# Landmark attention and routed experts: where values are weighed, how expert rows are carried, and parts of 8, 48 and 8 tiles

## The chip, the cores and the metric

The program runs on one core of one Trainium2 chip. The metric is device microseconds (us) of one execution. Engines: TensorE (PE; its weight loads are PEld), VectorE (DVE), ScalarE (ACT), GpSimd (POOL) and SyncE (SP), which issues most transfers. PEq, ACTq and so on are an engine's queue of instructions, register work included. All arithmetic is in fp32.

## The reference

Four layers, each on a layer norm without parameters, are added to x of shape (4, 2048, 256): landmark attention, an FFN in fp4, a state space layer and a mixture of experts.

```python
x = x + _L0_attn_ref(_layernorm(x, axis=-1), ...)
x = x + _L0_ffn_ref(_layernorm(x, axis=-1), ...)
x = x + _L1_attn_ref(_layernorm(x, axis=-1), ...)
x = x + _L1_ffn_ref(_layernorm(x, axis=-1), ...)
```

The change touches the end of the first and the whole of the last:

```python
attn1 = softmax(sim1)             # sim1: queries against 64 landmarks, 16 heads
out = attn1 @ (attn2_inv @ (attn3 @ v))
out = out @ Wout + bout
...
probs = jax.nn.softmax(gating, axis=-1)          # 8 experts
topk_w, sel = jax.lax.top_k(probs, 2)
h = jnp.einsum('td,eid->tei', x, w1)             # 2 * 512 wide
y = h[..., INTER:] * silu(h[..., :INTER])
out = jnp.einsum('tei,ehi,te->th', y, w2, combine)
```

## The kernel before

x stays in SBUF as 64 tiles of 128 tokens by 256. The stages run one after the other, with a barrier of all engines between blocks. Within a block every engine has its own program in the order in which it is written, and waits on semaphores.

**Attention, last loop.** For each of 4 batches, 16 tiles go through a software pipeline. A stage with lag k handles tile (step - k) in a step. VectorE does, in this order: weigh (lag 3, L507: output values by inverse sums, into `aoT`), centre (lag 0: the maximum over 1024 columns at L498, the subtraction at L500), update (lag 4: x += product at L514, layer norm statistics at L516). ScalarE: copies of the turned weights (`e1T`, lag 1, L618), the exponential (lag 0, L612), the inverse of the sums as a logarithm and an exponential (`rd`, lag 2, L625 and L627). TensorE: similar (lag 0, L817), turn_e1 (lag 1, L829, waits for the exponential), output (lag 4, L851, the product of `aoT` and `Wout`), attend (lag 2, L843, waits for `e1T` and for `aoT` of the tile before). The weigh step waits for `rd` of its tile. `link` puts a semaphore wait right behind an instruction; CHAIN counts these.

**Experts.** After routing on VectorE, the tiles are dealt with in three parts (`PART_TILES`: 16, 32 and 16 tiles). The rows of a part are grouped by expert in DRAM (`rows_in`), each expert's group padded to full slots of 128 rows; a part has 2 * tiles + 8 slots (40, 72 and 40, so 152). For each tile, a 128x256 normalised copy of x (`xr`) is made (L2119), and two indirect DMAs on GpSimd's queue (L2126) scatter it to the rows `pos` gives. Part 0 has a block of its own ahead of the slot loop; its normalising is VectorE's. Parts 1 and 2 are normalised and scattered by GpSimd while the slots of the parts before are computed.

The slot loop: SyncE loads a slot of rows into `xi` four slots ahead (L2195), TensorE turns it (L2234), ScalarE copies it to `xT` (L2271), TensorE multiplies with `w1` of the slot's expert (L2243; the expert's number is loaded into a register from `te` at L2238), ScalarE takes the silu (L2276), VectorE multiplies (L2291), TensorE turns (L2252), VectorE copies (L2296), TensorE multiplies with `w2` (L2260, register load at L2256), ScalarE copies to `yo` (L2281), SyncE stores it to `rows_out` (L2199). TensorE's order in step n: first product of slot n, turning of y of n-1, turning of x of n+1, second product of n-2.

Once a part's slots are stored, GpSimd fetches each tile's two rows per token back (`ya`, L2135), weighs them (L2184) and adds them to x (L2187), for parts 0 and 1 while the loop runs. For the last part, a third block does this: 32 fetches on GpSimd, and weigh-and-add in one instruction on VectorE (L2312). Four tiles at a time go out.

## Time and profile before

| | us |
|---|---|
| median of 3 runs | 3391.05 |
| lowest to highest | 3389.92 to 3392.19 |
| the profiled execution, its own time | 3390.4 |
| its span | 3388.6 |
| TensorE busy in the span | 2766.8 (82%) |
| VectorE busy | 1693.8 (50%) |
| ScalarE busy | 1018.5 (30%) |
| GpSimd busy | 991.8 (29%) |
| mean granted TensorE clock | 0.893 of full speed |

The stages by time from the span's start: load to 31 us; attention to about 1040; FFN to about 1725; state space to about 2310; experts to the end, with the slot loop from 2449 to 3339. Busy time is not the limit by itself: TensorE's share is an average over stages, some of which wait for other engines. So each edit is read in its own stage, in the timeline, and by what ends an engine's idle time there.

### The profile page before, as it was taken

What the parts mean: (1) busy time and instruction counts of PE and PEld (TensorE: products, weight loads), DVE (VectorE), ACT (ScalarE), POOL (GpSimd) and SP (SyncE); (2) the same over time, 40 slices, a digit from 0 to 9 for tenths busy, and PEclk for the clock granted to TensorE, in tenths of its full rate; (3) what the DMA queues carried; (4) which work ended last, traced back from release to release, by engine and by line L of the source; (5) the groups of instructions that cost most, each with busy time, mean ns of one, the idle gap of its engine ahead of it and who ended that gap; (6) DMA issues with size and microseconds to landing.
All of it is one profiled execution on the core that took longest, in us unless ns stands there. A gap on an engine that the chain in (4) does not pass through costs nothing. (4 is left out here: it accounts for less than half of the span.)

```text
span 3388.6 us, 53216 instructions
## 1 busy us (share of the span) xinstructions
PE 2766.8 (82%) x17900; PEld 1863.4 (55%) x17901; DVE 1693.8 (50%) x2840; ACT 1018.5 (30%) x2311; POOL 991.8 (29%) x1049
## 2 busy tenths in 40 slices
PE   4888978978972899999958677766099999999994
PEld 2665665655652566666634335745066666666662
DVE  4565465465467888888745453356322222222222
ACT  2343353453452222222213235632022222222220
POOL 1001001001002455545512232232475180001885
PEclk9899899899896999999968886568599999999997
DMA  3000000000002400000000000025132131111333
GB/s 116 2 2 2 2 2 1 2 2 1 2 2 88 174 1 0 0 0 0 1 15 31 25 37 7 0 71 180 65 128 101 56 104 51 45 45 58 104 111 101
DMA packets 89607, 147.02 MB, mean 43 GB/s; under 512 B 12824, under 2 KB 67736, under 8 KB 89240
## 3 DMA queue, kind: packets, MB, share of 16 engines
q1 hardware_dynamic: 75400, 104.63, 9.2%
q0 software_dynamic: 14016, 39.86, 3.6%
q8 instruction: 117, 1.92, 0.2%
q14 instruction: 74, 0.61, 0.1%
HBM read 71.05 MB, written 73.40 MB: 43 GB/s over the span
## 5 line engine op out<-in xcount | busy, mean ns | idle before, releaser
L2243 PE MATMUL moe_ps<-moe_w,moe_xT 128*128 x1216 | 549.4, 595 | 1.7 <-ACT moe_xT L2271 1.7
L2291 DVE TENSOR_TENSOR moe_y<-moe_sg,moe_ps 128x512 f32<-128x512 f32 x152 | 104.5, 688 | 704.7 <-PE moe_ps L2243 669.4
L2243 PEld LDWEIGHTS moe_ps<-moe_w,moe_xT 128*128 128x128 f32 x1216 | 231.9, 191 | 229.7 <-issue 222.1
L1177 PE MATMUL ffn_ps_gu<-ffn_w_gu_T,ffn_xqT 128*128 128x352 f32 x1024 | 324.3, 470 | 5.0 <-DVE ffn_h L1142 4.5
L2260 PE MATMUL moe_ps<-moe_w,moe_yT 128*128 x1216 | 287.5, 380 | 0.0
L2135 POOL DMA_INDIRECT moe_ya<-rows_out,moe_pos x128 | 124.9, 976 | 469.1 <-issue 341.8
L334 POOL TENSOR_TENSOR x<-x,att_bo 128x256 f32 x64 | 46.2, 757 | 734.0 <-DVE att_xn L353 734.0
L1177 PEld LDWEIGHTS ffn_ps_gu<-ffn_w_gu_T,ffn_xqT 128*128 128x128 f32 x1024 | 191.6, 192 | 122.8 <-issue 26.8
L1198 PE MATMUL ffn_ps_y<-ffn_w_d_T,ffn_hqT 128*128 128x256 f32 (+1 forms) x768 | 195.3, 396 | 51.2 <-ACT ffn_hqT L1066 50.0
L2260 PEld LDWEIGHTS moe_ps<-moe_w,moe_yT 128*128 128x128 f32 x1216 | 219.4, 190 | 23.5
L1085 POOL TENSOR_TENSOR ffn_ah<-ffn_ah,ffn_mh 128x704 f32<-128x704 f32 x64 | 108.5, 1695 | 296.3 <-DVE ffn_ah L895 296.3
L1198 PEld LDWEIGHTS ffn_ps_y<-ffn_w_d_T,ffn_hqT 128*128 128x128 f32 (+1 forms) x768 | 135.2, 189 | 100.9 <-ACT ffn_hqT L1066 66.6
L1056 ACT ACTIVATE ffn_sg<-ffn_ps_gu 128x704 f32<-128x704 f32 x64 | 48.7, 760 | 470.0 <-PE ffn_ps_gu L1177 470.0
L2126 POOL DMA_INDIRECT rows_in<-moe_xr,moe_pos x128 | 125.8, 983 | 121.0 <-DVE moe_xr L2119 83.6
L2271 ACT COPY moe_xT<-moe_ps 128x256 f32<-128x256 f32 x152 | 56.6, 372 | 346.1 <-PE moe_ps L2234 346.1
L2276 ACT ACTIVATE moe_sg<-moe_ps 128x512 f32<-128x512 f32 x152 | 90.7, 597 | 204.9 <-PE moe_ps L2243 204.9
L1750 PE MATMUL ssm_ps<-ssm_sq,ssm_average 128*128 128x64 f32 x304 | 100.8, 436 | 36.4 <-ACT ssm_sq L1723 36.1
L2281 ACT COPY moe_yo<-moe_ps 128x256 f32<-128x256 f32 x152 | 56.6, 372 | 213.6 <-PE moe_ps L2260 213.6
L2252 PEld LDWEIGHTS moe_ps<-ident,moe_y 128*128 128x128 f32 x608 | 75.9, 140 | 79.8 <-issue 79.7
L650 PE MATMUL att_ps<-att_xnT,att_wqkv 128*128 128x512 f32 x256 | 118.9, 622 | 0.0
L1088 POOL TENSOR_TENSOR ffn_hq<-ffn_ah,ffn_s_h 128x704 f32<-128x704 f32 x64 | 116.8, 1825 | 6.0 <-POOL ffn_ah L1085 1.9
L567 ACT ACTIVATE att_e<-att_ps,att_nm 128x512 f32<-128x512 f32 x128 | 87.1, 686 | 76.3 <-DVE att_nm L392 76.3
(348 smaller groups left out, 5357.3 us busy)
## 6 DMA issues: line engine op xcount, KB each, us to landing
rows_in<-ffn_zeros SPq DMA_DIRECT2D x38, 512.0 KB, 5.9
moe_xi<-rows_in SPq DMA_DIRECT2D x152, 128.0 KB, 2.1
rows_out<-moe_yo SPq DMA_DIRECT2D x152, 128.0 KB
x<-in_hidden SPq DMA_DIRECT2D x8, 1024.0 KB, 12.0
gate_scratch<-ssm_gate SPq DMA_DIRECT2D x16, 512.0 KB, 2.6
ssm_gin<-gate_scratch SPq DMA_DIRECT2D x16, 512.0 KB, 4.0
moe_w<-in_w1T SPq DMA_DIRECT2D x2, 4096.0 KB, 19.4
out<-x POOLq DMA_DIRECT2D x12, 512.0 KB, 3.6
```

The source lines that it names most:

```text
L650: ins = pe.matmul(ps[:, 2 + m, :], wqkv[:, k, m * P:(m + 1) * P], xnT[:, g % 2, k, :], start=(k == 0), stop=(k == KD - 1))
L1085: pool.tensor_tensor(ah[:, slot, :], ah[:, slot, :], mh[:, slot, :], ALU.subtract).then_inc(s["gh"], 1)
L1088: pool.tensor_tensor(blocks_x(hq[:, slot, :]), blocks_x(ah[:, slot, :]), s_h[:, slot, :, None].broadcast_to((P, FB, FP4_BLOCK)), ALU.mult) ...
L1177: ins = pe.matmul(ps_gu[:, n, 0:FF_HALF], xqT[:, slot, k * P:(k + 1) * P], w_gu_T[:, k, n * FF_HALF:(n + 1) * FF_HALF], start=(k == 0), st ...
L1198: ins = pe.matmul(ps_y[:, 0:D], hqT[0:w, slot, k * P:(k + 1) * P], w_d_T[0:w, k, :], start=(k == 0), stop=(k == KF - 1))
L1750: pe.matmul(ps[:, 5 + h, 0:CHUNKS], average[:], sq[:, h, :], start=True, stop=True).then_inc(vs[h], 1)
L2126: pool.indirect_dma_start(out=rows_in[part_of(i)], out_offset=bass.IndirectOffsetOnAxis(ap=pos[:, n, i:i + 1], axis=0), in_=xr[:, i % SC, ...
L2135: pool.indirect_dma_start(out=ya[:, i % SC, n, :], out_offset=None, in_=rows_out[part_of(i)], in_offset=bass.IndirectOffsetOnAxis(ap=pos[: ...
L2243: ins = pe.matmul(ps[:, 1 + 2 * slot + half, :], xT4[:, slot, k * P:(k + 1) * P], w1[:, k, bass.ds(expert * (2 * INTER) + half * INTER, IN ...
L2260: ins = pe.matmul(ps[:, 6 + slot, 0:D], yT[:, slot, k * P:(k + 1) * P], w2[:, k, bass.ds(expert * D, D)], start=(k == 0), stop=(k == KI - 1))
L2276: act.activation(sg[:, slot, :], ps[:, 1 + 2 * slot, :], ACT.Silu).then_inc(s["sg"], 1)
L2291: dve.tensor_tensor(y[:, slot, :], sg[:, slot, :], ps[:, 2 + 2 * slot, :], ALU.mult).then_inc(s["y"], 1)
```

## The change

**Attention.** VectorE's weigh of tile t-3 moves from ahead of the maximum of tile t to between the maximum and the subtraction; the maximum gets a semaphore of its own (`mx`), so its `link` goes (CHAIN 40 to 24). TensorE's output product moves ahead of turn_e1.

```diff
-                        link(dve.tensor_reduce(top, sim, X_AXIS, ALU.max))
+                        dve.tensor_reduce(top, sim, X_AXIS, ALU.max).then_inc(s["mx"], 1)
+                        if t >= 3:
+                            weigh(t - 3)
+                        need(dve, s["mx"], b, 16, t + 1)
...
-                    steps_of([(0, similar), (1, turn_e1), (4, output), (2, attend)])
+                    steps_of([(0, similar), (4, output), (1, turn_e1), (2, attend)])
```

VectorE's queue in the steady part of the last attention loop, before (`att_aoT` is written by weigh, `att_mx1` by the maximum, `att_e13` by the subtraction):

```order
L507 TENSOR_TENSOR att_aoT<-att_ps,att_rd 128x256
L498 TENSOR_REDUCE att_mx1<-att_ps 128x16
L107 REGISTER_ALU
L500 TENSOR_TENSOR att_e13<-att_ps,att_mx1 128x1024
L514 TENSOR_TENSOR x<-x,att_ps 128x256
L516 ISA
L516 BN_STATS stats<-x 128x6
```

and now:

```order
L502 TENSOR_REDUCE att_mx1<-att_ps 128x16
L514 TENSOR_TENSOR att_aoT<-att_ps,att_rd 128x256
L507 TENSOR_TENSOR att_e13<-att_ps,att_mx1 128x1024
L521 TENSOR_TENSOR x<-x,att_ps 128x256
L523 ISA
L523 BN_STATS stats<-x 128x6
```

The weigh row stands between the maximum and the subtraction instead of ahead of both, and one register row is gone. On TensorE, in one step before:

```order
L817 MATMUL att_ps<-att_klm,att_qT 128x128 x8
L829 MATMUL att_ps<-ident,att_e13 128x128 x8
L851 MATMUL att_ps<-att_wout,att_aoT 128x256 x2
L843 MATMUL att_ps<-att_e1T,att_w2 32x128 x8
L843 MATMUL att_ps<-att_e1T,att_head_ones 32x128 x8
```

and now:

```order
L830 MATMUL att_ps<-att_klm,att_qT 128x128 x8
L864 MATMUL att_ps<-att_wout,att_aoT 128x256 x2
L842 MATMUL att_ps<-ident,att_e13 128x128 x8
L856 MATMUL att_ps<-att_e1T,att_w2 32x128 x8
L856 MATMUL att_ps<-att_e1T,att_head_ones 32x128 x8
```

The output product (out of `att_wout`) stands ahead of the turning of `att_e13`.

**Rows that carry more.** A row of x in SBUF becomes 266 wide: 256 values, the token's layer norm scale and shift, and its 8 expert probabilities. So the scatter takes the row as it is; `xr` and its normalising go. VectorE normalises a slot after its load (`arrive`, lag -2), with each row's own scale and shift. ScalarE loads the slot's expert number, copies the column of that expert's probability to `wrow`, and then scales `yo` by it. What is fetched back is thus only added. Every other reader of x now finds the rows of a tile 1064 bytes apart from the next tile's, where it was 1024.

**Parts.** 8, 48 and 8 tiles, with 2 * tiles + 7 slots: 23, 103 and 23, so 149. Tiles of part 0 are added on GpSimd in pairs. Those of parts 1 and 2 are fetched in pairs by GpSimd (`fetch_pair`, four buffers) and added by VectorE (`add_pair`, lag 5), the first 23 of 28 pairs in the slots of the last part, 5 after the loop. The third block is gone. SyncE sends the output.

```diff
-PART_TILES = (TILES // 4, TILES // 2, TILES // 4)
+PART_TILES = (TILES // 8, TILES - TILES // 4, TILES // 8)
...
-PART_SLOTS = tuple(2 * tiles + EXPERTS for tiles in PART_TILES)
+PART_SLOTS = tuple(2 * tiles + EXPERTS - 1 for tiles in PART_TILES)
...
+        def scatter_part(pool, part):
+            for i in tiles_of(part):
+                for n in range(2):
+                    pool.indirect_dma_start(
+                        out=rows_in[part], out_offset=bass.IndirectOffsetOnAxis(ap=pos[:, n, i:i + 1], axis=0),
+                        in_=sh.rows[:, i, :], in_offset=None).then_inc(s["scattered"], 16)
+            pool.wait_ge(s["scattered"], 32 * (PART_FIRST[part] + PART_TILES[part]))
...
+        def add_pair(eng, pair, u):
+            eng.wait_ge(fetched[u], 16 * (pair - (u - PHASE) % 4) + 64)
+            for n in range(2):
+                for e in range(2):
+                    i = PAIR_TILE + 2 * pair + e
+                    ins = eng.tensor_tensor(sh.x[:, i, :], sh.x[:, i, :], ya[:, u, e, n, :], ALU.add)
+                ins.then_inc(s["fin"], 1)
...
+                    for pair in range(LATE_PAIRS):
+                        if 2 * pair == PART_TILES[1]:
+                            stored(2)
+                        at_least(pool, s["fin"], 2 * (pair - 3))
+                        fetch_pair(pool, PAIR_TILE + 2 * pair, (pair + PHASE) % 4, fetched[(pair + PHASE) % 4])
...
-                        pe.wait_ge(load_sems[u], (n - u) * 4 + 16)
+                        pe.wait_ge(s["xa"], n + 1)
...
+                        expert = act.value_load(te[0:1, bass.ds(n, 1)], min_val=0, max_val=E8 - 1)
+                        at_least(act, s["yo"], n - 3)
+                        act.copy(wrow[:, u:u + 1], xi[:, u, bass.ds(expert + ROW_PROBS, 1)]).then_inc(s["ww"], 1)
                         act.copy(xT4[:, slot, :], ps[:, 0, 0:D]).then_inc(s["xt4"], 1)
...
-                        act.copy(yo[:, slot, :], ps[:, 6 + slot, 0:D]).then_inc(s["yo"], 1)
+                        act.wait_ge(s["ww"], n + 1)
+                        act.activation(yo[:, slot, :], ps[:, 6 + slot, 0:D], ACT.Copy, scale=wrow[:, u:u + 1]).then_inc(s["yo"], 1)
...
+                    def arrive(n, slot, u, part, place):
+                        dve.wait_ge(load_sems[u], (n - u) * 4 + 16)
+                        dve.tensor_scalar(xi[:, u, 0:D], xi[:, u, 0:D], xi[:, u, ROW_SCALE:ROW_SCALE + 1],
+                                          xi[:, u, ROW_SHIFT:ROW_SHIFT + 1], ALU.mult, ALU.add).then_inc(s["xa"], 1)
```

ScalarE's queue in the slot loop, before, three rows a slot (`moe_sg` is the silu):

```order
L2271 COPY moe_xT4<-moe_ps 128x256
L2281 COPY moe_yo<-moe_ps 128x256
L2276 ACTIVATE moe_sg<-moe_ps 128x512
L2271 COPY moe_xT4<-moe_ps 128x256
L2281 COPY moe_yo<-moe_ps 128x256
```

and now (ISA rows are register work):

```order
L2292 TENSOR_LOAD moe_te
L2292 ISA x2
L2294 ISA
L2294 COPY moe_wrow<-moe_xi 128x1
L2295 COPY moe_xT4<-moe_ps 128x256
L2306 ACTIVATE moe_yo<-moe_ps,moe_wrow 128x256
L2300 ACTIVATE moe_sg<-moe_ps 128x512
```

A register load, its register work and the copy of one column stand between the wait for the turned slot and the copy to `xT4`.

Smaller edits: three copies put probabilities, scale and shift into the rows during routing; the table of experts by slot is worked out part by part; `rows_in` is cleared in the FFN with 1064 bytes a row; two FFN tiles share memory with a tile of its preparation.

## Rows read from the trace of the kernel before

**Rows 1.** Windows: us, each engine's busy us (count), PEclk, DMA share, GB/s.
```profile
203.00:280.00 77.00, 59.67 (x936) 46.38 (x936) 54.20 (x75) 44.32 (x78) 0.00 (x0) 0.94 0.01 2
...
2650.00:2690.00 40.00, 40.00 (x153) 25.19 (x153) 9.02 (x14) 9.39 (x21) 0.00 (x0) 1.00 0.15 44
```

**Rows 2.** Timeline, one attention tile: start, us, engine, line, tiles, [idle before].
```profile
235.03 1.22 DVE L500 TENSOR_TENSOR att_e<-att_ps,att_mx 128x1024 f32<-128x1024 f32 x1
...
236.31 0.73 PE L817 MATMUL att_ps<-att_klm,att_qT 32*128 32x128 f32 x16 [0.60 <-DVE att_e L500]
...
237.40 1.09 PE L829 MATMUL att_ps<-ident,att_e 128*128 128x128 f32 x8 [0.36 <-ACT att_e L612]
...
238.10 0.42 DVE L507 TENSOR_TENSOR att_aoT<-att_ps,att_rd 128x256 f32<-128x256 f32 x1 [0.95 <-ACT att_rd L627]
...
238.44 1.21 DVE L498 TENSOR_REDUCE att_mx<-att_ps 128x16 f32<-128x1024 f32 x1
...
239.69 1.22 DVE L500 TENSOR_TENSOR att_e<-att_ps,att_mx 128x1024 f32<-128x1024 f32 x1
```

**Rows 3.** Waits: waiter, releaser, us in total, times, longest.
```profile
DVE att_aoT L507 <- ACT att_rd L627: 71.1, 64, 2.4
...
PE moe_ps L2234 <- DMA moe_xi<-rows_in: 61.8, 1, 61.8
```

**Rows 4.** Timeline, expert stage: the first part's scatters, then the next block.
```profile
2408.07 0.46 DVE L2119 TENSOR_SCALAR moe_xr<-x,rstd,shift 128x256 f32<-128x256 f32 x1 [2.08 <-DMA rows_in<-moe_xr,moe_pos]
...
2408.20 0.96 POOL L2126 DMA_INDIRECT rows_in<-moe_xr,moe_pos  x1 [0.30 <-issue]
...
2441.08 0.96 POOL L2126 DMA_INDIRECT rows_in<-moe_xr,moe_pos  x1 [0.30 <-DMA rows_in<-moe_xr,moe_pos]
...
2446.94 0.55 POOL L2119 TENSOR_SCALAR moe_xr<-x,rstd,shift 128x256 f32<-128x256 f32 x1 [4.90 <-POOLq L2149]
```

**Rows 5.** Timeline, one expert slot in the steady loop.
```profile
3001.03 0.38 PE L2234 MATMUL moe_ps<-ident,moe_xi 128*128 128x128 f32 x2
...
3001.45 0.37 ACT L2271 COPY moe_xT<-moe_ps 128x256 f32<-128x256 f32 x1 [1.77 <-PE moe_ps L2234]
...
3002.76 0.41 PEld L2243 LDWEIGHTS moe_ps<-moe_w,moe_xT 128*128 128x128 f32 x2
...
3002.98 3.60 PE L2243 MATMUL moe_ps<-moe_w,moe_xT 128*128 x8
...
3008.80 3.60 PE L2243 MATMUL moe_ps<-moe_w,moe_xT 128*128 x8
```

**Rows 6.** Timeline, second expert slot, where TensorE waits for xT.
```profile
2456.44 0.37 ACT L2271 COPY moe_xT<-moe_ps 128x256 f32<-128x256 f32 x1 [1.99 <-PE moe_ps L2234]
...
2456.95 3.70 PE L2243 MATMUL moe_ps<-moe_w,moe_xT 128*128 x8 [0.55 <-ACT moe_xT L2271]
```

**Rows 7.** Source line 2256, a value load on TensorE's queue: ns min/median/max.
```profile
L2256 PEldq FUSED_REGOPS  x216: 42/151/151, 2462.9 to 3335.5; - x108
...
L2256 PEldq TENSOR_LOAD <-moe_te x152: 296/302/909, 2462.5 to 3335.2; - x152
```

**Rows 8.** Source line 1739, the only value load on ScalarE's queue.
```profile
L1739 ACTq TENSOR_LOAD <-ssm_flag x1: 486/486/486, 2251.9 to 2251.9; - x1
```

**Rows 9.** Timeline, ScalarE in the FFN: short copies back to back.
```profile
1403.20 0.27 ACT L1065 COPY ffn_hqT<-ffn_ps_h 128x128 f32<-128x128 f32 x1
1403.35 0.27 ACT L1066 COPY ffn_hqT<-ffn_ps_h 64x128 f32<-64x128 f32 x1
```

**Rows 10.** Timeline, end: last multiply, last fetch, last combine.
```profile
3332.39 0.69 DVE L2291 TENSOR_TENSOR moe_y<-moe_sg,moe_ps 128x512 f32<-128x512 f32 x1 [4.53 <-PE moe_ps L2243]
...
3380.79 0.94 POOL L2135 DMA_INDIRECT moe_ya<-rows_out,moe_pos  x1 [0.30 <-issue]
...
3383.54 1.00 DVE L2312 SCALAR_TENSOR_TENSOR x<-moe_ya,moe_weight,x 128x256 f32<-128x256 f32 x2 [1.47 <-DMA moe_ya<-rows_out,moe_pos]
```

**Rows 11.** Timeline, VectorE, load stage: statistics of one group of eight tiles.
```profile
10.48 2.71 DVE L190 BATCH_NORM_STATS2 stats<-x 128x6 f32<-128x256 f32 x8 [0.29 <-DMA x<-in_hidden]
```

More of the change, by code:

```diff
@@ L518, in update @@
                             ins.then_inc(s["batch"], 1)
-                    steps_of([(3, weigh), (0, centre), (4, update)])
+                    for step in range(BATCH_TILES + 4):
+                        if step < BATCH_TILES:
+                            centre(step)
+                        elif step < BATCH_TILES + 3:
+                            weigh(step - 3)
+                        if step >= 4:
+                            update(step - 4)
                     assert links[0] == CHAIN, links[0]
@@ L1033, in _ @@
                     for first in range(0, rows.shape[0], P * ZERO_ROWS):
[L1034 to L1035 removed]
+                        each = min(ZERO_ROWS, (rows.shape[0] - first) // P)
+                        sp.dma_start(rows[first:first + P * each, :].rearrange("(p r) d -> p (r d)", p=P),
+                                     zeros[:, 0:each * ROW]).then_inc(s["cleared"], 16)
                         n += 1
@@ L1896, in moe_stage @@
         xn tx xt lg lt rexp rmath counts
-        rn placed yw tx4 xt4 h sg y ty yt d yo fin sent outd""" + " " +
+        scattered placed xa ww tx4 xt4 h sg y ty yt d yo sent fin own added own_sent""" + " " +
         " ".join(f"in{i}" for i in range(4)) + " " + " ".join(f"st{i}" for i in range(2)) + " " +
-        " ".join(f"g{i}" for i in range(4)) + " " + " ".join(f"sc{i}" for i in range(4)))
+        " ".join(f"g{i}" for i in range(4)))
     with ExitStack() as ctx:
@@ L2176, in moe_stage @@
             store_sems = [s["st0"], s["st1"]]
-            def pool_add(pool, i):
-                pool.wait_ge(fetched[i % SC], 32 * (i // SC + 1))
-                for n in range(2):
-                    if i or n:
-                        pool.wait_ge(s["fin"], 2 * i + n)
-                    pool.tensor_scalar(yw[:, n, :], ya[:, i % SC, n, :], weight[:, n, i:i + 1], None,
-                                       ALU.mult).then_inc(s["yw"], 1)
-                    pool.wait_ge(s["yw"], 2 * i + n + 1)
-                    pool.tensor_tensor(sh.x[:, i, :], sh.x[:, i, :], yw[:, n, :], ALU.add).then_inc(s["fin"], 1)
             with nc.Block() as block:
@@ L2199, in store, with send @@
                         sp.dma_start(rows_out[part][bass.ds(place * P, P), :], yo[:, slot, :]).then_inc(store_sems[slot], 16)
-                    run_slots(sp, PART_SLOTS, [(-4, load), (2, store)])
-                    for q in store_sems:
-                        sp.wait_ge(q, 16 * SLOTS // 2)
+                    def send(n, slot, u, part, place):
+                        if part == PARTS - 1 and (u - PHASE) % 2:
+                            send_pairs(sp, place)
+                    run_slots(sp, PART_SLOTS, [(-4, load), (2, store), (6, send)])
+                    for parity, q in enumerate(store_sems):
+                        sp.wait_ge(q, 16 * ((SLOTS + 1 - parity) // 2))
+                    for pair in range(LOOP_PAIRS, LATE_PAIRS):
+                        if pair % 2:
+                            send_pairs(sp, pair)
+                    sp.wait_ge(s["sent"], 16 * (LATE_PAIRS // 2))
                 @block.gpsimd
@@ L2226, in _, with stored @@
-                    pool.wait_ge(s["sent"], 16 * (PART_FIRST[-1] // OG))
+                        scatter_part(pool, part)
+                        pool.sem_inc(s["placed"], 1)
+                    def stored(part):
+                        done = SLOT_FIRST[part] + PART_SLOTS[part]
+                        for parity, q in enumerate(store_sems):
+                            pool.wait_ge(q, 16 * ((done + 1 - parity) // 2))
+                    stored(0)
+                    for pair in range(OWN_PAIRS):
+                        fetch_pair(pool, 2 * pair, pair, s["own"])
+                        pool.wait_ge(s["own"], 64 * (pair + 1))
+                        for n in range(2):
+                            for e in range(2):
+                                x_ = sh.x[:, 2 * pair + e, :]
+                                ins = pool.tensor_tensor(x_, x_, ya[:, pair, e, n, :], ALU.add)
+                            ins.then_inc(s["added"], 1)
+                            pool.wait_ge(s["added"], 2 * pair + n + 1)
```

147 lines of the change are left out of this document (56 added, 91 removed).

## The prediction

> **What bounds the kernel now.** The time is a sum over stages, so the stages that the change touches are read one by one. The windows come first: in a stretch of the last attention loop TensorE is busy 59.7 of 77 us and VectorE 54.2, so neither is full, while in the slot loop of the experts TensorE is busy all of 40 us at a granted clock of 1.00, which is 2.4 GHz [rows 1]. The first loop waits for something, the second is TensorE's.
>
> The timeline of one attention tile shows what it waits for [rows 2]. From one subtraction to the next are 4.66 us (235.03 to 239.69). VectorE idles 0.95 of them ahead of its weigh instruction, until ScalarE's inverse sums are there, and the maximum of the next tile stands behind that wait. TensorE idles 0.60 until the subtraction is done and 0.36 until the exponential is. Without their idle times VectorE has 3.71 us of work a tile and TensorE 3.70. The waits' total says how often: 71.1 us in 64 tiles [rows 3].
>
> In the expert stage TensorE starts only after part 0's scatter: it waits 61.8 us for the first slot's load [rows 3], and the scatters are issued one every 0.96 + 0.30 = 1.26 us [rows 4]. Then a slot takes 5.82 us (3002.98 to 3008.80) [rows 5]. The end is the mirror image: 32 fetches at 0.94 + 0.30 = 1.24 us, with VectorE adding behind them [rows 10].
>
> **The attention edit.** After it the maximum of tile t no longer waits for `rd`. It needs TensorE's similar product, which starts 0.06 us after the subtraction ends (236.25 to 236.31) and takes 0.73, so it is ready at 0.79, while update and statistics keep VectorE until about 0.9. Weigh then follows the maximum, some 2.1 us after the subtraction's end; `rd` comes at 238.10 - 236.25 = 1.85, so its wait is covered by 0.3 us. What is late next is TensorE: with output ahead of turn_e1 the product needs nothing that is still open, and the exponential is no longer waited for, but attend waits for the weigh of the tile before, at about 2.6, when TensorE arrives there at about 2.7. Both engines have 3.7 us of work and hand over to each other once, so I take 3.85 us a tile, a gain of 0.81. In each of 4 batches 13 tiles have weigh and centre in one step: 52 x 0.81 = 42. The remaining waits (71.1 - 52 x 0.95 = 22 us) lie in the pipeline's filling and draining; draining keeps its order, filling gains, and I take a quarter: 6. Sum 48. Bounds: a step of 4.2 us and nothing else gives 24; all of the waits in the 52 steps and half of the others give 60.
>
> **Head of the expert stage.** 16 scatters instead of 32 ahead of the loop: 16 x 1.26 = 20.2. The first no longer waits for a normalised tile: 0.5. Routing gains three copies and loses some of its table work on one partition, both under 1 us: 0. Sum 20.7. Rows of 1064 bytes instead of 1024 are not in the trace; were each 10% dearer, 2 us would be lost here.
>
> **Part 1's scatter under part 0's slots.** 96 scatters now must hide behind 23 slots, where 64 hid behind 40. They start with the block (GpSimd's first instruction there was at 2446.94 [rows 4]) and take 96 x 1.26 = 121, with about 3 more to land: 124 us into the block. Slot 23's rows are loaded ahead in step 19, when SyncE's queue, which also holds the stores, gets to it; TensorE turns them in step 22, about 3 + 22 x 5.82 + 4 = 135 us in. Stores behind the waiting load hold ScalarE's copies to `yo` from about 130. So there are 6 us to spare, or 0.06 us a scatter: nothing, but just so. VectorE's arrive runs beside it. In the trace such a 0.46 us tensor_scalar beside a scatter leaves it at 0.96 [rows 4].
>
> The Trainium skill speaks against this arrangement: by "SBUF — State Buffer", section "SBUF: two separate sides", GpSimd cannot write its descriptors while VectorE runs a two-port operation such as an fp32 copy within SBUF. By that rule each arrive would hold the scatters for up to its 0.46 us, 23 x 0.46 = 11 us in all, and the loop would stall some 5 us; the trace disagrees, with 0.96 as it was.
>
> **Three slots fewer.** 3 x 5.82 = 17.5.
>
> **The new work on ScalarE.** Turned rows are ready at 3001.03 + 0.38 = 3001.41; ScalarE's copy starts at 3001.45 and ends at 3001.82; TensorE's weight load, which needs it, starts at 3002.76 [rows 5]. Where it had to wait, it came 0.14 after the copy's end (2456.44 + 0.37 to 2456.95) [rows 6]. Slack: 3002.76 - 3001.82 - 0.14 = 0.80 us. Into this gap come, in order, a register load, register work, and a copy of 128x1. On TensorE's queue the load takes 0.30 (median) and the work 0.15 [rows 7]; with their gaps and the address I count 0.75. The only load on ScalarE's took 0.49 [rows 8]; it was the first of its line, and TensorE's longest was 0.91. Short copies on ScalarE overlap: 128x128 to the next start took 0.15 for a duration of 0.27 [rows 9], so one column costs about 0.1. Together 0.85 against 0.80: a delay of 0.05 in each of 146 slots, 7 us. Bounds: 0 if the load is a little shorter, 0.25 a slot or 36 us if every load takes 0.49. In the first three slots, where TensorE waits for the copy anyway, the 0.85 is paid in full, and arrive delays the first by 0.5: 3.
>
> The Trainium skill, "DMA: Bandwidth & Descriptors", section "Latency and other measured facts", puts the floor of a register load at about 600 ns. By it the delay would be some 0.35 a slot, and the time about 44 us higher; the trace shows 0.30 on TensorE's queue 152 times, half the page's floor.
>
> VectorE's new work is covered: 0.69 + 0.68 for the two present instructions, about 0.5 for arrive and 4 x 0.5 for a pair (weigh-and-add took 1.00 for two [rows 10]) are 3.9 of 5.82 us.
>
> **The end.** Count from M, the start of the last multiply (3332.39) [rows 10]. Before, the end of the span is 56.2 later. Now VectorE adds pair 17 behind the last multiply and copy, until M + 3.4. Only then may GpSimd fetch pair 21, since it is three pairs ahead at most, and it has 7 pairs, 28 fetches of 1.25, to go: M + 38.4, whatever the last slots do. The last lands 1.5 later, is added in 2.0, and goes out in 4.1 as before (3388.6 - 3384.5): M + 46.0. Gain 10, not the 20 that 16 fetches fewer would suggest. Bounds 6 and 16.
>
> **The load stage.** Rows of x now start at multiples of 1064 bytes. VectorE's statistics (2.71 us a group) pace it, after an idle of 0.29 for the data [rows 11]. I take 1 us dearer; if transfers were a quarter slower, 6.
>
> **The sum.** -48 - 20.7 - 17.5 + 7 + 3 - 10 + 1 = -85. The profiled execution took 3390.4 (its span and 1.8 around it), 0.65 below the median of the runs. 3390.4 - 85 + 0.65 = 3306.
>
> **Rivals.**
> Attention halfway: TensorE and VectorE wait for each other in turn at the new hand-over (weigh to attend has 0.1 us of slack, weigh to `rd` 0.3) and a tile takes 4.2 us. 24 of the 48 come: 3330. For it: two engines with equal work in a ring. Chance 0.12.
> The register load is not hidden: 0.35 a slot instead of 0.05, by the first load's 0.49 plus dearer register work, gives 44 more: 3350. Against it: 152 loads at 0.30 on a like queue. The skill's floor stands on this side. Chance 0.13.
> Scatters are dearer, the side on which it ends slower: a row of more than 1024 bytes is handled as two pieces, and a scatter takes 2.2 us instead of 1.26. The head then gains 5 instead of 20; part 1's scatter takes 211 us, 80 more than slots cover, and TensorE stands. 3306 + 15 + 80 = 3401. It decides from 1.32 us a scatter, where the cover ends, and turns the whole change to a loss at about 2.1. For it: no row over 1024 bytes is scattered in this trace. Chance 0.03.
> Both unknowns come out well: attention 57, nothing on ScalarE, the end 14 better: 3286. Chance 0.07.
> My forecast, 3290 to 3322 around 3306, has the remaining 0.65.
>
> Runs of this kernel can tell about 0.2% (7 us) from no change. Every case but the scatters' is faster by more, so faster 0.96, same 0.01, slower 0.03. The range leaves out the scatters, the upper half of the register load and the rim of the good case: 3282 to 3342.
>
> **What will show it.** Right: subtractions 3.8 to 3.9 us apart, VectorE's idle ahead of weigh near zero; slots 5.82 to 5.9 apart in the loop, 149 of them; the load at slot 23 landing without a wait of TensorE; 1.26 per scatter; GpSimd issuing fetches without a gap through the end, about 46 us from last multiply to end. Wrong: a wait of TensorE for `xT` in every slot; a wait once around 135 us into the loop; TensorE idle ahead of attend; a load stage that ends after 36 us.

## The result, and the profile after

| | before | after |
|---|---|---|
| median of 4 runs, us | 3390.49 | 3279.65 |
| lowest to highest | 3389.92 to 3392.19 | 3278.09 to 3280.11 |
| span of the profiled execution | 3388.6 | 3276.3 |

The ratio is 0.9675 with a 95% interval of 0.966 to 0.969: 111 us less, where 85 were forecast. Faster was right; the time, 3279.65, lies 2.35 us below the predicted range's low end of 3282. The spans differ by 112.3 us, and all stage times below are of these profiled executions.

The page's engine line after the change. TensorE's share is 83%, VectorE has more to do than before, GpSimd less:

```profile
PE 2735.1 (83%) x17834; PEld 1850.1 (56%) x17835; DVE 1747.2 (53%) x3054; ACT 1038.0 (32%) x2452; POOL 794.6 (24%) x814
```

**Attention.** The timeline of VectorE and TensorE over one tile (start, us, engine, line, tiles, [idle before]); it answers to [rows 2]:

```profile
237.26 1.22 DVE L507 TENSOR_TENSOR att_e<-att_ps,att_mx 128x1024 f32<-128x1024 f32 x1
...
238.60 0.73 PE L830 MATMUL att_ps<-att_klm,att_qT 32*128 32x128 f32 x16
...
239.26 1.13 PE L864 MATMUL att_ps<-att_wout,att_aoT 128*128 128x256 f32 x4
239.39 1.23 DVE L502 TENSOR_REDUCE att_mx<-att_ps 128x16 f32<-128x1024 f32 x1
...
240.22 1.04 PE L842 MATMUL att_ps<-ident,att_e 128*128 128x128 f32 x8
240.53 0.41 DVE L514 TENSOR_TENSOR att_aoT<-att_ps,att_rd 128x256 f32<-128x256 f32 x1
240.87 1.21 DVE L507 TENSOR_TENSOR att_e<-att_ps,att_mx 128x1024 f32<-128x1024 f32 x1
...
241.19 0.65 PE L856 MATMUL att_ps<-att_e1T,att_w 128*32 128x128 f32 x16
```

From one subtraction (L507 now) to the next are 3.61 us, and 3.60 is the usual distance. No row of VectorE and none of TensorE's products has idle time ahead of it: TensorE's two waits of 0.60 and 0.36 are gone. The waits (waiter, releaser, us in total, times, longest) that answer to [rows 3]:

```profile
PE moe_ps L2255 <- DVE moe_xi L2325: 40.2, 1, 40.2
...
DVE att_aoT L514 <- ACT att_rd L640: 14.4, 12, 1.3
```

71.1 us in 64 tiles have become 14.4 in 12. These are the last three tiles of each batch, where the pipeline drains.

**Experts.** For [rows 4], the line of all 128 scatters (durations in ns, min/median/max, first and last start); for [rows 5], the timeline of the new work on ScalarE in a slot, between TensorE's turning and its next product:

```profile
L2132 POOL DMA_INDIRECT rows_in<-x,moe_pos x128: 956/960/1154, 2331.2 to 2497.8; - x128
```

```profile
3215.34 0.38 PE L2255 MATMUL moe_ps<-ident,moe_xi 128*128 128x128 f32 x2
...
3216.47 0.19 ACT L2294 COPY moe_wrow<-moe_xi 128x1 f32 x1 [2.48 <-PE moe_ps L2255]
3216.56 0.37 ACT L2295 COPY moe_xT<-moe_ps 128x256 f32<-128x256 f32 x1
...
3217.08 0.41 PEld L2264 LDWEIGHTS moe_ps<-moe_w,moe_xT 128*128 128x128 f32 x2
...
3217.29 1.45 PE L2264 MATMUL moe_ps<-moe_w,moe_xT 128*128 x3
```

A scatter still takes 0.96 us, although its rows are 1064 bytes. In the slot, 3215.34 + 0.38 = 3215.72 is when the turned rows are ready; the register load, the address and the 128x1 copy come ahead of the copy to `xT`, which starts at 3216.56. TensorE's weight load, which needs this copy, starts 0.15 us after its end (3216.93 to 3217.08). The hand-over itself takes 0.14 [rows 6], so nothing is to spare, and yet a slot takes 5.82 us as before. The register load on ScalarE, for [rows 7] and [rows 8]:

```profile
L2292 ACTq TENSOR_LOAD <-moe_te x149: 272/278/888, 2357.9 to 3221.6; - x149
```

**The end**, for [rows 10]: the last multiply (M), GpSimd's one short wait behind it, the last fetch, and the last adds:

```profile
3226.80 0.69 DVE L2316 TENSOR_TENSOR moe_y<-moe_sg,moe_ps 128x512 f32<-128x512 f32 x1 [3.06 <-issue]
...
3229.82 0.94 POOL L2151 DMA_INDIRECT moe_ya<-rows_out,moe_pos  x1 [1.13 <-DVE x L2161]
...
3264.83 0.95 POOL L2151 DMA_INDIRECT moe_ya<-rows_out,moe_pos  x1 [0.30 <-issue]
3267.61 1.56 DVE L2161 TENSOR_TENSOR x<-x,moe_ya 128x256 f32<-128x256 f32 x4 [2.78 <-DMA moe_ya<-rows_out,moe_pos]
```

M + 38.0 is the last fetch, M + 49.5 the end of the span, 7.1 behind the end of the last adds (3269.17).

**Where the 112.3 us came from**, each figure the difference of two start times in the two traces:

| stretch | forecast | measured |
|---|---|---|
| start to the last update of attention (1030.9 to 965.9) | -48, +1 for loading | -65.0 |
| FFN, state space, routing, to the first scatter | 0 | -5.4 |
| scatters of part 0, to TensorE's first turning | -20.7 | -21.2 |
| first slots | +3 | +3.5 |
| three slots of 5.82 | -17.5 | -17.5 |
| ScalarE in each further slot | +7 | 0 |
| last multiply to the end (56.2 to 49.5) | -10 | -6.7 |
| sum | -85 | -112.3 |

### The profile page after: what moved, and what is told of

Read it like the earlier page. It is cut to its first block and busy times, and to the rows that moved or that the text cites. A ratio compares the mean times of both kernels' runs of the same rounds, so it can differ in the third digit from the quotient of the medians.

```text
span 3276.3 us, 53762 instructions
## 1 busy us (share of the span) xinstructions
PE 2735.1 (83%) x17834; PEld 1850.1 (56%) x17835; DVE 1747.2 (53%) x3054; ACT 1038.0 (32%) x2452; POOL 794.6 (24%) x814
## 5 line engine op out<-in xcount | busy, mean ns | idle before, releaser
L2264 PE MATMUL moe_ps<-moe_w,moe_xT 128*128 x1192 | 539.0, 595 | 4.2 <-ACT moe_xT L2295 4.2
L2264 PEld LDWEIGHTS moe_ps<-moe_w,moe_xT 128*128 128x128 f32 x1192 | 223.9, 191 | 232.1 <-issue 222.7
L2294 ACT COPY moe_wrow<-moe_xi 128x1 f32 x149 | 28.5, 191 | 428.5 <-PE moe_ps L2255 419.8
L2132 POOL DMA_INDIRECT rows_in<-x,moe_pos x128 | 123.1, 962 | 128.8 <-PEq L2173 84.3
L1765 PEld LDWEIGHTS ssm_ps<-ssm_sq,ssm_average 128*128 128x128 f32 x304 | 79.4, 321 | 51.2 <-ACT ssm_sq L1738 51.2
```

The lines of the kernel that those rows point to most:

```text
L1765: pe.matmul(ps[:, 5 + h, 0:CHUNKS], average[:], sq[:, h, :], start=True, stop=True).then_inc(vs[h], 1)
L2132: pool.indirect_dma_start(out=rows_in[part], out_offset=bass.IndirectOffsetOnAxis(ap=pos[:, n, i:i + 1], axis=0), in_=sh.rows[:, i, :], in ...
L2264: ins = pe.matmul(ps[:, 1 + 2 * slot + half, :], xT4[:, slot, k * P:(k + 1) * P], w1[:, k, bass.ds(expert * (2 * INTER) + half * INTER, IN ...
```

## Experiments

### Halves of the attention edit, and the expert part alone

First the kernel before with both halves of the attention edit (a1), with the first half alone (a2), and with the second alone (a3):

```diff
-                        link(dve.tensor_reduce(top, sim, X_AXIS, ALU.max))
+                        dve.tensor_reduce(top, sim, X_AXIS, ALU.max).then_inc(s["mx"], 1)
+                        if t >= 3:
+                            weigh(t - 3)
+                        need(dve, s["mx"], b, 16, t + 1)
...
-                    steps_of([(0, similar), (1, turn_e1), (4, output), (2, attend)])
+                    steps_of([(0, similar), (4, output), (1, turn_e1), (2, attend)])
```

> The kernel before with the attention edit alone, both halves of it. The trace of the changed kernel gives 65 us less at the end of the last attention loop (last update 1030.9 to 965.9) and some 6 us less between there and the router. Theory: both belong to this edit or to none, so attention alone gives 65; the 6 us come from the wider rows of x and stay away. Then the median is 3390.5 - 65 = 3325.5, ratio 0.981. Rival A, the prediction's term: 48, so 3342.5, ratio 0.986; then 17 us of what the changed kernel shows by that point come from elsewhere. Rival B: the 6 us come with the attention edit too, 3319.5, ratio 0.979.

> The kernel before with only the weigh instruction moved between maximum and subtraction; TensorE's order stays. Theory: the 0.95 us of waiting for the inverse sums goes, but turning still stands ahead of output, so TensorE keeps its 0.36 us of waiting for the exponential, and the step is 3.60 + 0.36 = about 3.95 us: 52 x 0.35 = 18 us less gain than both halves, 47 us, median 3343. Rival: this half does everything and the step is 3.60, median as with both halves.

> The kernel before with only the output product ahead of turning; VectorE's order stays. Theory: the weigh instruction still waits for the inverse sums with the next maximum behind it. Output takes 0.97 us ahead of turning, of which the wait for the exponential hid 0.36, so turned tiles, attend and the inverse sums come some 0.6 us later and the ring over VectorE gets longer, not shorter: step 4.66 to 5.2 us, median 3390 to 3420. Rival: the 0.36 us of waiting goes and nothing else, 52 x 0.36 = 19 us less, 3372.

| | median us | ratio, 95% interval | span | step, us; last update of attention |
|---|---|---|---|---|
| a1, both | 3327.5 | 0.982 (0.9805 to 0.984) | 3323.2 | 3.60; 964.5 |
| a2, weigh alone | 3336.9 | 0.985 (0.984 to 0.987) | 3330.2 | 3.56 and 3.96 in turn; 973.6 |
| a3, output alone | 3381.7 | 0.998 (0.997 to 0.999) | 3381.5 | 4.66; 1021.9 |

The theory holds for a1: 63 us by the medians, 65.4 in the span, 66.4 at the last update. The prediction's 48 is refuted. For a2 both expectations missed somewhat: the step is 3.76 in the mean, since TensorE waits for the exponential (0.34) in every other tile only; -57 at the last update. For a3 I expected a loss or 19 us of gain; it is 9, and none of it is in the steps: by the last update some 3 lie in filling and draining, 5 between the batches (170.0, 166.5 and 167.5 us where it was 169.8, 169.5 and 169.5) and 1 ahead of the loop. The timeline of a3 shows why:

```profile
234.05 1.22 DVE L500 TENSOR_TENSOR att_e<-att_ps,att_mx 128x1024 f32<-128x1024 f32 x1
...
235.31 1.06 ACT L612 ACTIVATE att_e<-att_e 128x1024 f32<-128x1024 f32 x1 [0.86 <-DVE att_e L500]
...
235.33 0.73 PE L817 MATMUL att_ps<-att_klm,att_qT 32*128 32x128 f32 x16 [0.99 <-DVE att_e L500]
...
236.27 0.37 ACT L625 ACTIVATE att_rd<-att_ps 128x256 f32<-128x256 f32 x1
236.67 0.42 ACT L627 ACTIVATE att_rd<-att_rd 128x256 f32<-128x256 f32 x1
...
237.12 0.42 DVE L507 TENSOR_TENSOR att_aoT<-att_ps,att_rd 128x256 f32<-128x256 f32 x1 [0.95 <-PE att_ps L851]
237.46 1.22 DVE L498 TENSOR_REDUCE att_mx<-att_ps 128x16 f32<-128x1024 f32 x1
...
238.71 1.22 DVE L500 TENSOR_TENSOR att_e<-att_ps,att_mx 128x1024 f32<-128x1024 f32 x1
```

Subtraction to exponential 1.26, to the two steps of `rd` 0.96 and 0.40, to weigh 0.45, to the maximum 0.34, to the next subtraction 1.25: together 4.66, a ring over VectorE and ScalarE in which TensorE's order has no place. So a3 removes a wait of TensorE (0.36) and gets another (0.60 has become 0.99).

Then the changed kernel with the attention edit undone, by the same diff read backwards (b1).

> The changed kernel with the attention edit undone: the expert part alone. Attention alone gave 65.6 us in the trace and 63 by the medians, the whole change 111. Theory: the two parts add up, so this one gives 46 to 48 us and the median is 3343 (ratio 0.986), and the window of SSM's output products (which was 3.3 us shorter in the changed kernel and with the weigh half alone, not with both halves) may fall either way, 3 us. Rival: the wider rows of x speed up the stages between, and this gives 53 us, 3338, with FFN and SSM 5 us shorter in its trace.

3342.3 us, ratio 0.985 (0.984 to 0.987), span 3342.1: 46.5 less in the span than before. With a1's 65.4 these are 111.9 of 112.3, so the parts add up. But its trace also has 5 to 7 us less between attention and the experts, which speaks for the rival's mechanism; c1, below, takes that up.

### What sets the step of 3.60

```diff
-                        need(dve, s["xu"], b, 16, t + 1)
-                        ins = dve.bn_stats(sh.stats[:, i, :], sh.x[:, i, :])
                         if t == BATCH_TILES - 1:
-                            ins.then_inc(s["batch"], 1)
+                            need(dve, s["xu"], b, 16, t + 1)
+                            dve.bn_stats(sh.stats[:, i, :], sh.x[:, i, :]).then_inc(s["batch"], 1)
```

> The changed kernel with the statistics after each attention tile's update left out, but for the last of a batch (so the values after it are not the reference's). It takes 0.43 us of VectorE's 3.60 a tile away. Theory: the step is the ring of subtraction (1.21), similar product (0.13 + 0.79 to the next maximum), maximum (1.14 to weigh) and weigh (0.33), together 3.60, and TensorE has 3.40 us of work in it: step 3.55 to 3.60, 0 to 4 us less in all. Rival, the prediction's way of counting: VectorE's sum of work sets it, and the step falls to 3.4 us (TensorE's work), 52 x 0.2 = 10 us and more less.

3278.8 us, ratio 0.9675 (0.966 to 0.969), the changed kernel's. Its timeline, VectorE and two of TensorE's weight loads, the second of which opens the similar product:

```profile
238.53 1.21 DVE L507 TENSOR_TENSOR att_e<-att_ps,att_mx 128x1024 f32<-128x1024 f32 x1
...
239.20 0.46 PEld L855 LDWEIGHTS att_ps<-att_e1T,att_head_ones 128*32 128x32 f32 x16
...
239.86 0.54 PEld L829 LDWEIGHTS att_ps<-att_klm,att_qT 32*128 32x128 f32 x16 [0.20 <-DVE att_e L507]
...
240.65 1.23 DVE L502 TENSOR_REDUCE att_mx<-att_ps 128x16 f32<-128x1024 f32 x1 [0.59 <-PE att_ps L829]
...
241.79 0.41 DVE L514 TENSOR_TENSOR att_aoT<-att_ps,att_rd 128x256 f32<-128x256 f32 x1
242.13 1.22 DVE L507 TENSOR_TENSOR att_e<-att_ps,att_mx 128x1024 f32<-128x1024 f32 x1
```

The 0.43 us taken out of VectorE's work come back as 0.59 of idle time ahead of the maximum, waiting for the similar product, and the step stays at 3.60 (238.53 to 242.13). So VectorE's sum of work does not set it. The expectation's ring does add up: subtraction to similar 1.33, to the maximum 0.79, to weigh 1.14, to the subtraction 0.34. But its first term is not the ring's own. In [rows 2] similar starts 0.06 us after the subtraction it waits for (236.25 to 236.31), here 0.12 after it (239.74 to 239.86). Between the end of attend's last weight load (239.66) and similar's first lie 0.20 us. So they do in a2, in a step where the subtraction had long ended, at 234.31:

```profile
233.10 1.21 DVE L503 TENSOR_TENSOR att_e<-att_ps,att_mx 128x1024 f32<-128x1024 f32 x1
...
234.14 0.46 PEld L852 LDWEIGHTS att_ps<-att_e1T,att_head_ones 128*32 128x32 f32 x16
...
234.80 0.54 PEld L826 LDWEIGHTS att_ps<-att_klm,att_qT 32*128 32x128 f32 x16 [0.20 <-issue]
```

The same 0.20 us stand there without a wait for another engine, so in a4 too, as in the changed kernel, TensorE's own queue lets similar start, whatever releaser the profile names. In the changed kernel this queue takes 0.66 us from similar to output, 0.96 to turning, 0.97 to attend and 1.01 to the next similar, 3.60 in all, and not 3.40 as expected. The ring over VectorE alone would take 1.21 + 0.06 + 0.79 + 1.14 + 0.34 = 3.54. It shows once a batch, from the fourth subtraction to the fifth, where TensorE has no output product yet: 3.53. So the step is TensorE's by 0.06 us. This is read from the traces; no run takes work from TensorE alone.

### The price of ScalarE's new work

```diff
+                        again = act.value_load(te[0:1, bass.ds(n, 1)], min_val=0, max_val=E8 - 1)
                         at_least(act, s["yo"], n - 3)
+                        act.copy(wrow[:, 4 + u:5 + u], xi[:, u, bass.ds(again + ROW_PROBS, 1)])
```

> The changed kernel with the register load, its address and the one-column copy on ScalarE done twice in each slot (149 times). One such set took 0.75 to 0.85 us (turned rows ready at 3215.72, copy to xT starts at 3216.56) and cost nothing: the slot stayed at 5.82. Theory: the set just fills the gap that TensorE leaves (0.8 us), so a second set, 0.28 + 0.15 + gaps + 0.10 = about 0.55 to 0.65, is paid nearly in full: slot 6.35, +80 us, median 3360. Rival: the gap is wider than it seems because ScalarE's queue runs loads ahead of its engine, and a second set costs under 0.2 a slot: under 3310.

3365.0 us, ratio 0.992 (0.991 to 0.994). The multiplies run from 2365.8 to 3314.7, 148 slots of 6.41 in the mean: a second set costs 0.59 us a slot, and TensorE now waits for `xT` in each:

```profile
  ACT moe_xT L2297: 53.3, 149
```

So the first set is free only because it just fits. The rival is refuted.

### The cover of the scatters, and the end

The changed kernel with other parts: 8, 46 and 10 tiles (b2), and 6, 48 and 10 (b4; it leaves its last two tiles unsent, so its end is a transfer short).

```diff
-PART_TILES = (TILES // 8, TILES - TILES // 4, TILES // 8)
+PART_TILES = (8, 46, 10)
```

> The changed kernel with parts of 8, 46 and 10 tiles instead of 8, 48 and 8. Theory: the end is set by GpSimd's fetches, one pair of tiles a slot while VectorE's combine gates them, and then 7 pairs of 5 us behind the last multiply (M), the last fetch issued at M + 38. With 27 slots in the last part instead of 23, pairs 0 to 22 (all of part 1) are fetched within the loop, and behind M stand the last slot's store (about M + 8) and 5 pairs: M + 33, 5 us less. 92 scatters instead of 96 hide under part 0, which takes the 0.3 us of waiting there. Median 3274.5, ratio to the changed kernel 0.9985. Rival: the end is set by landing and sending, not by the count of fetches: within 1 us of 3279.7.

> The changed kernel with parts of 6, 48 and 10 tiles. 12 scatters instead of 16 ahead of the loop: 5 us earlier. Part 1's 96 scatters (96 x 1.26 = 121 us, and 3 to land) stand under 19 slots instead of 23. Theory of the cover, by the prediction's count: the deadline is about 107 us into the block instead of 130, so TensorE waits about 17 us once for the first slot of part 1, and the median is 3274.5 (as with parts 8, 46, 10) - 5 + 17 = 3286. Rival: the cover is looser than counted (in the changed kernel no wait showed but 0.3 us), the wait is under 10 us and the time is at or below that of parts 8, 46, 10.

b2: 3273.2 us, ratio 0.9652 (0.964 to 0.967), 6.5 us below the changed kernel's median. From M (3230.5) to the end of the span (3274.9) are 44.4, where it was 49.5: the 5 us of the theory. (M itself comes 3.7 us later in this trace, whose execution, 3276.7, was the slowest of the five.)

```profile
3230.54 0.69 DVE L2316 TENSOR_TENSOR moe_y<-moe_sg,moe_ps 128x512 f32<-128x512 f32 x1 [3.06 <-issue]
...
3239.36 0.95 POOL L2151 DMA_INDIRECT moe_ya<-rows_out,moe_pos  x1 [18.23 <-DMA rows_out<-moe_yo]
```

GpSimd now waits 18.2 us for the last slot's store, at M + 8.8, and the 20 fetches behind it, the last at 3263.4, end the kernel. b4: 3278.0 us. TensorE waits once for the first slot of part 1:

```profile
2475.06 0.42 DVE L2325 TENSOR_SCALAR moe_xi<-moe_xi 128x256 f32<-128x256 f32 x1 [15.49 <-DMA moe_xi<-rows_in]
...
2475.53 0.69 PE L2255 MATMUL moe_ps<-ident,moe_xi 128*128 128x128 f32 x2 [11.09 <-DVE moe_xi L2325]
```

From its first product to M are 13 us more than in b2 (881.4 against 868.5), 11.1 of them this wait. The prediction's count gave 17. So the cover exists and is some 4 to 6 us wider than counted; with 23 slots it holds, with 19 it does not.

### Wider rows alone, and the changed kernel again

The kernel before with the layout of the change and nothing else (c1), and the changed kernel profiled once more (c3):

```diff
-        self.x = sb("x", [P, TILES, D])
+        self.rows = sb("x", [P, TILES, ROW])
+        self.x = self.rows[:, :, 0:D]
...
-        xn = sb("xn", [P, XS, D])
-        ax = sb("ax", [P, XS, D])
+        wide = sb("wide", [P, 2, XS * D])
+        xn = wide[:, 0, :].rearrange("p (s d) -> p s d", s=XS)
+        ax = wide[:, 1, :].rearrange("p (s d) -> p s d", s=XS)
...
-            w_a = psb("w_a", [P, 2, W])
+            w_a = wide
```

> The kernel before with the memory layout of the change alone: rows of x at 1064 bytes, and FFN's weight buffers shared with its row buffers; no instruction is moved. In the traces the window of SSM's output products (first to last weight load) lasted 49.1 us before, with both attention halves and with output ahead; 45.7 with the expert part alone, 45.6 in the changed kernel and 45.8 with the weigh half alone. Theory: it is not the layout but where TensorE's granted clock falls to its lower level, which shifts with anything ahead; then the window is 49 or 45.7 and nothing else moves, and the median stays within 4 us of 3391, a load stage within 0.5 us included. Rival: the layout gives this gain, here too: window 45.7, FFN and SSM together 5 to 7 us shorter, median 3384 to 3386. Second rival: wider rows cost in the load stage, up to 6 us.

> The changed kernel itself, profiled a second time and timed beside the two others. It tells how steady its stage times are: if the window of SSM's output products is again 45.6 us and FFN and SSM together again 5 us shorter than with the attention edit alone, the place of the lower clock is settled by the program; if the window is 49 us, it falls by chance. Expected: settled by the program, median 3279.7, span within 1.5 us of 3276.3.

c1: 3384.1 us in 10 runs, ratio 0.9988 (0.998 to 0.9998), span 3382.5, the router's last result 5.4 us earlier than before (2361.4, was 2366.8). c3: 3278.1 us, span 3275.9, with the same stage times as the first profile within 1.5 us. My theory of the clock falls: the layout gives the gain, though by the medians, where it is barely clear of noise, only 3.5 us of it. The traces agree with one another: from the last update of attention to the router's first product are 1288 to 1289 us in the ten with the wide rows and 1293 to 1297 in the four without. The line of GpSimd's four-tile additions to x at the end of the state space stage, before and in c1:

```profile
L1852 POOL TENSOR_TENSOR x<-x,ssm_go x16: 2340/2352/2811, 2266.0 to 2312.5; 128x1024 f32<-128x1024 f32 x16
```

```profile
L1855 POOL TENSOR_TENSOR x<-x,ssm_go x16: 2169/2177/2632, 2263.3 to 2305.4; 128x1024 f32<-128x1024 f32 x16
```

2352 ns (median) with tiles' rows 1024 bytes apart, 2177 with 1064; the changed kernel has 2176, and a1, without the wide rows, 2348. VectorE's multiply of `ssm_y` next to it shrinks too, and it ends the same time after GpSimd's second addition in both layouts:

```profile
2283.97 4.66 POOL L1852 TENSOR_TENSOR x<-x,ssm_go 128x1024 f32<-128x1024 f32 x2 [1.76 <-DVE ssm_go L1828]
...
2287.57 1.61 DVE L1818 TENSOR_TENSOR ssm_y<-ssm_y,ssm_ct 128x512 f32<-128x512 f32 x1
```

```profile
2280.15 4.32 POOL L1855 TENSOR_TENSOR x<-x,ssm_go 128x1024 f32<-128x1024 f32 x2 [1.76 <-DVE ssm_go L1831]
...
2283.75 1.28 DVE L1821 TENSOR_TENSOR ssm_y<-ssm_y,ssm_ct 128x512 f32<-128x512 f32 x1
```

2283.97 + 4.66 = 2288.63 and 2287.57 + 1.61 = 2289.18, 0.55 later; 2280.15 + 4.32 = 2284.47 and 2283.75 + 1.28 = 2285.03, 0.56 later. The same multiply takes 0.69 where no addition runs beside it. So it waits for GpSimd, and each of the 8 steps of this stage is 2 x 0.175 = 0.35 us shorter. By the Trainium skill, "SBUF — State Buffer", section "SBUF: two separate sides", a VectorE instruction with two inputs in SBUF and a GpSimd instruction that reads SBUF exclude each other: the one that starts first holds a shared pair of ports for the whole instruction, and the other stands until it ends. These rows agree, with the multiply done 0.55 us after the addition. The 0.35 in 8 steps, 2.8 us, are half of the 5.4; the rest stays open; some 2 us of it lie ahead of the stage's last loop, whose first weight load is at 2258.2 before and at 2256.2 in c1. Loading cost nothing: the last statistics of x end at 31.2 before, and at 31.0 in c1 and in the changed kernel.

### A finer end

Two tries on parts 8, 46 and 10: c2 adds and sends the last pair tile by tile, d1 leaves the long block ahead of the last wait.

```diff
+        def add_last(eng, u):
+            for e in range(2):
+                i = TILES - 2 + e
+                eng.wait_ge(s[("la", "lb")[e]], 32)
...
+            for fin, first, tiles in ((2 * LATE_PAIRS - 2, TILES - 4, 2), (2 * LATE_PAIRS - 1, TILES - 2, 1),
+                                      (2 * LATE_PAIRS, TILES - 1, 1)):
```

> Parts of 8, 46 and 10 tiles, and the end made finer: the last pair of tiles is added and sent tile by tile, the pair before it is sent by itself, instead of one transfer of four tiles. With the coarse end the span stopped 7.2 us after VectorE's last add (before the change 4.1) and that add block took 1.56. Theory: the size of the last transfer (512 KB) makes up 3 of the 7.2, so 2.5 to 4 us go: median 3270, ratio to the changed kernel 0.997. Rival: the 7 us are the latency of issue and completion, and nothing is gained: 3273.

```diff
-                    sp.wait_ge(s["sent"], 16 * (LATE_PAIRS // 2))
...
+        with nc.Block() as block:
+            @block.sync
+            def _(sp):
+                sp.wait_ge(s["sent"], 16 * (LATE_PAIRS // 2))
```

> Parts of 8, 46 and 10 tiles, with SyncE's wait for the last transfers moved out of the slots' block into a small block behind it, so that all engines leave the long block while the last transfer is still under way. In the changed kernel and in two variants the span ends 7.1 us after VectorE's last add, 4.5 after the last packet of the transfer, and a packet of instructions is fetched 0.2 us before the end; before the change it was 4.1 and 1.4, with no such packet. Theory: leaving the long block needs instructions that are not there, and this fetch stands behind the last wait; ahead of it, it is hidden under the transfer, so the end comes 4 to 5 us after the last add: 2 to 3 us less than parts 8, 46, 10, median 3270.5. Rival: the 7 us are the transfer's own completion, and the end stays 7 us behind the last add, or a further block costs as much again: 3273 to 3275.

c2: 3272.5 us, ratio 0.966 (0.965 to 0.968); d1: 3274.3 us, ratio 0.966 (0.965 to 0.968). Neither differs from b2's 3273.2 by more than the runs scatter, and from M to the end of the span are 44.3 and 44.5 us, as in b2: both expectations of a gain fell. (c2, timed beside c3, is 5.7 us below it, which confirms the gain of the parts.) The span ends 7.1 us after the last add in c2 (3262.49 to 3269.6) and 7.5 in d1. The queues in the last 6.3 us of the changed kernel (GB/s in 40 slices, then the queue of instructions with its packets, MB and share), and in c2's last 6.6, where that queue has one packet too:

```profile
GB/s 52 332 338 358 351 332 364 345 338 358 163 0 0 0 0 0 0 0 0 0 0 0 0 0 0 0 0 0 0 0 0 0 0 0 0 0 0 0 52 0
...
q14 instruction: 1, 0.01, 0.4%
```

```profile
GB/s 0 0 192 360 236 6 0 0 0 0 0 0 0 0 0 0 0 0 0 0 0 0 0 0 0 0 0 0 0 0 0 0 0 0 0 0 0 0 50 0
```

The transfer's last packet lies 4.6 us before the end (29 of 40 slices), and with c2's smaller transfer 5.6; just ahead of the end comes one packet of instructions. In the kernel before, the last packet lay 1.4 us before the end, and no packet of instructions followed. So it is not the transfer's packets that the end waits for. But b4, which has no transfer left to wait for there, ends 1.3 us after its last add (3274.1 to 3275.4), without such a packet. So the 3 us more come only where a last transfer is waited for. What takes them was not found: a block of its own for the last wait does not move it.

## Why the prediction was wrong, step by step

**What bounds the kernel.** Right: the attention loop was a chain over engines, the slot loop is TensorE's, its clock there 1.00.

**The attention edit, the step that failed.** "I take 3.85 us a tile" and the total of 48. The mechanism was right, as a1 and a2 show: the wait for `rd` goes and turning no longer waits. But what bounds the step next is not the hand-over from weigh to attend that the prediction named; it is TensorE's own queue. And the size was off, in three terms:
- The step is 3.60. The prediction took both engines' 3.7 us of work and added 0.14 for a hand-over "to each other once". Both parts were too dear. TensorE's 3.70 and VectorE's 3.71 were the old step less its idle times, and there a row behind a wait costs more than one that follows at once. On TensorE similar to turning was 1.09 - 0.36 = 0.73 [rows 2], and similar to output is now 0.66. On VectorE maximum to subtraction was 1.25 and weigh to maximum 0.34 [rows 2]; with weigh in between they are 1.14 + 0.34. And no hand-over comes on top: attend starts 0.25 us after weigh's end (240.94 to 241.19), the ring over VectorE needs 3.54, and TensorE's queue takes its 3.60 without a wait (a4). Forecast 42; measured 12 steps a batch at 1.06 less, 51. (The prediction counted 13; the first of them, 5.23 before, is in the next term.)
- Filling and draining: 6 forecast, 7 measured. From the first subtraction of a batch to its last update the four batches took 79.7 us each, and now 64.4, 65.4, 65.5 and 65.5: 58 in all.
- Between batches nothing was forecast. From the last update of a batch to the first subtraction of the next, through untouched instructions, 169.8, 169.5 and 169.5 us have become 167.1, 166.6 and 166.6: 8.5. The granted clock falls at another moment there. Windows of 10 us, 50 to 80 us behind the last update of batch 0 (columns as in [rows 1]):

```profile
333.20:343.20 10.00, 7.16 (x39) 5.64 (x38) 8.33 (x12) 0.63 (x1) 0.00 (x0) 0.83 0.00 0
343.20:353.20 10.00, 6.78 (x79) 4.89 (x79) 5.17 (x9) 3.75 (x10) 0.00 (x0) 0.79 0.01 2
353.20:363.20 10.00, 10.00 (x92) 7.20 (x88) 2.37 (x4) 1.76 (x3) 0.00 (x0) 0.53 0.01 2
```

```profile
319.30:329.30 10.00, 6.70 (x46) 4.51 (x44) 8.81 (x14) 0.63 (x1) 0.00 (x0) 1.00 0.00 0
329.30:339.30 10.00, 7.25 (x84) 6.03 (x86) 4.96 (x9) 4.33 (x11) 0.00 (x0) 0.66 0.01 2
339.30:349.30 10.00, 9.97 (x118) 7.04 (x114) 3.67 (x6) 3.07 (x7) 0.00 (x0) 0.66 0.01 2
```

The clock's shortfall against full speed is 0.17, 0.21 and 0.47 of 10 us before, 8.5 us, and 0, 0.34 and 0.34 after, 6.8: 1.7 of the 2.7 us of this stretch, if TensorE's work follows it. A window of 0.53 is near the 1.2 GHz level, 1.00 is 2.4 GHz. Over the whole stretch behind batch 0 TensorE is busy 146.7 us before and 143.6 now, with the same 1672 instructions. The gain itself comes with the attention edit: the nine other traces with both halves have 166.5 to 168.1 us in these stretches, and b1 and c1, without them, 169.4 to 169.8. How the edit moves the clock stays open, and it is not the shorter step as such: a3, with the step as before, has 170.0, 166.5 and 167.5. The first subtraction comes 1.4 us later than before; TensorE is busy 143.9 us up to it before and 145.9 now, again with the same 1672 instructions, at a granted clock of 0.95 and 0.94.

**Head.** Right: 21.2 against 20.7; 16 scatters fewer at an unchanged 1.26. **Part 1's scatters under part 0.** Right in the outcome; the spare time was 6 us by count and some 10 by b4. The Trainium skill's rule on descriptors, weighed in the prediction, is not seen here: a scatter stays at 0.96 us beside VectorE's arrive.

**Three slots fewer**: 17.5, right. **ScalarE.** Too dear by 7: forecast was 0.85 us of new work against 0.80 of slack. It took 0.84 in the trace (3215.72 to 3216.56), of which 0.04 was there before (3001.41 to 3001.45 [rows 5]), so the delay is the slack of 0.80 to the hundredth, and no wait came of it. The tie was seen and decided the wrong way, and that it came out so exactly is luck; b3 shows that nearly all of a further set is paid. The register load took 0.28 (median), its longest 0.89. First slots: 3.5 against 3.

**The end.** The fetches were forecast to be done at M + 38.4 and were at M + 39.0 (3264.83 + 0.95), so that step was right, and b2 confirms what gates them. The adds begin 1.8 later (forecast 1.5) and take 1.6 (2.0). The end is 7.1 behind them, where 4.1 was taken over from before: that is the 3 us by which the gain is 6.7 and not 10.

**The load stage.** No cost, where +1 was taken, and a gain of 5.4 behind attention, most or all of it from the same wider rows (c1), which no step had.

Against the forecast of -85 the misses are: attention -17 (steps and filling -10, between batches -8.5, a start 1.4 later), ScalarE -7, wider rows and loading -6, the end +3. Their sum is -27.

**Rivals.** Attention halfway and the dearer register load and scatter did not occur. The good case (attention 57, ScalarE 0, the end better) was the nearest and had 0.07; it lacked the two gains in untouched code.

## What to carry to other kernels

When instructions of a loop are reordered, add up start-to-start distances in the new order, around each ring of engines and along each engine's own queue, not durations or idle-free totals of the old order. The longest of these sums is the step, and no hand-over is added on top. Work that is not on it, like the statistics here, is free, and a wait that is not on it, like TensorE's 0.36, gives nothing when it alone goes.
A change of timing or layout reaches code that was not edited: here 14 of 112 us lie there. A forecast that sums only edited stages needs a wider low end.
Balance parts by what is queued behind the loop: 8, 46 and 10 tiles take 3273.2 us against 3279.65, since all pairs of the middle part are fetched within the loop.

## What was not expected of the hardware

A GpSimd addition of 128x1024 on rows 1024 bytes apart took 2.35 us, and 2.18 on rows 1064 bytes apart (16 each in every trace). VectorE's 128x512 multiply within SBUF beside it ended 0.55 us after it in both cases.
A second copy of the same small set of ScalarE work cost 0.59 us a slot where the first cost nothing.
Ahead of the weight loads of similar stood 0.20 us in a4 with VectorE named as what ended them, and in a2 with nothing named. What told a real wait was the distance from the subtraction's end: 0.06 in the kernel before, 0.12 in a4.
From the last add to the end of the span were 4.1 us in the kernel before and in a1, and 7.1 to 7.5 in all versions with the new end (the changed kernel twice, b1, b2, b3, c2, d1), whether the last transfer was 512 or 128 KB; with no transfer to wait for (b4) it was 1.3.
